# Unread matmuls beside the projections of an audio-tower kernel

**Trace summary.** The page is one execution under the profiler, slowest core; times in us unless marked ns, Lnnn a source line. Parts: engine busy times, 40 slices in busy tenths (PEclk is TensorE's granted clock), DMA queues, the critical chain, the costliest instruction groups (busy, mean ns, idle before and its releaser), DMA issues.

```text
span 340.4 us, 5623 instructions; the slowest of 8 cores (334.2 to 340.4 us)
## 1 busy us (share of the span) xinstructions
PE 298.4 (88%) x1763; PEld 229.1 (67%) x1763; DVE 216.2 (64%) x590; ACT 161.6 (47%) x466; POOL 147.8 (43%) x108
## 2 busy tenths in 40 slices
PE   1797999999999999479798899988997898999981
PEld 1585788788888888343676576766675676766760
DVE  0452999393966002397444787877887787876655
ACT  3305362403030002369338777767786687644562
POOL 1454913494940000340643584549443944534310
PEclk9999999999999999759655999999999999999997
DMA  7945014514011000001799999999999998964013
GB/s 179 276 92 199 0 21 173 193 23 172 12 54 30 4 0 2 2 0 33 223 245 267 291 288 299 272 286 315 293 272 292 294 297 257 260 198 123 1 28 96
DMA packets 44619, 54.10 MB, mean 159 GB/s; under 512 B 4247, under 2 KB 42486, under 8 KB 43182
## 3 DMA queue, kind: packets, MB, share of 16 engines
q1 hardware_dynamic: 44066, 53.48, 53.7%
q10 hardware_dynamic: 524, 0.25, 0.3%
HBM read 27.76 MB, written 18.86 MB: 137 GB/s over the span
## 4 chain that ended last, share of the span: by engine, by line
DMA 27%; PE 12%; DVE 5%; ACT 3%; issue 2%; SPq 1%; DVEq 0%; ACTq 0%
DMA scratch_scores<-raw_sb 19%; DMA bd<-scratch_scores 9%; PE o_p L1152 3%; PE o_p L1121 2%; ACT e_sb L1211 2%; PE e_p L1134 2%; DVE x_neg L1275 1%; DVE e_t L979 1%; PE raw_p L1092 1%; PE raw_p L1171 1%; PE s_p L1107 1%; SPq L1011 1%; DVE y L1289 1%; ACT raw_sb L1204 1%; PE raw_p L1164 1%
## 5 line engine op out<-in xcount | busy, mean ns | idle before, releaser
L1074 POOL TENSOR_TENSOR e_sb<-e_sb,inverse 128x504 f32<-128x504 f32 x64 | 65.8, 1028 | 68.6 <-DVE inverse L1264 66.2
L375 PE MATMUL gram_p<-x_parts 128*128 128x512 f32 x336 | 83.3, 356 | 0.0
L1211 ACT ACTIVATE e_sb<-x_neg,neg_max 128x252 f32<-128x252 f32 x128 | 63.5, 498 | 38.3 <-DVE neg_max L1275 37.2
L1152 PE MATMUL o_p<-e_t,v_sb 128*32 128x128 f32 x512 | 67.8, 276 | 8.8 <-DVE y L1292 5.2
L375 PEld LDWEIGHTS gram_p<-x_parts 128*128 128x128 f32 x336 | 62.9, 188 | 10.7 <-issue 0.9
L1152 PEld LDWEIGHTS o_p<-e_t,v_sb 128*32 128x32 f32 x512 | 51.1, 110 | 20.2 <-issue 15.6
L1275 DVE CUSTOM_DVE_ANT_0 x_neg<-s_p,bd 128x252 f32<-128x252 f32 x128 | 48.2, 414 | 25.2 <-DMA bd<-scratch_scores 20.1
L316 POOL TENSOR_TENSOR x_raw<-x_raw,m_rows 128x3200 f32<-128x3200 f32 (+2 forms) x6 | 43.8, 7303 | 42.2 <-DMA x_raw<-in_x_rest 31.9
L1134 PE MATMUL e_p<-ident,e_sb 128*128 128x128 f32 x256 | 43.3, 293 | 2.0 <-POOL e_sb L1074 2.0
L378 PE MATMUL gram_p<-x_parts 128*128 128x512 f32 x112 | 44.1, 394 | 0.0
L1204 ACT ACTIVATE raw_sb<-raw_p 128x272 f32<-128x272 f32 x112 | 37.5, 383 | 9.3 <-PE raw_p L1092 9.2
(11 more groups left out here) (173 smaller groups left out, 322.0 us busy)
## 6 DMA issues: line engine op xcount, KB each, us to landing
scratch_scores<-raw_sb SPq DMA_DIRECT2D x32, 544.0 KB, 7.7
bd<-scratch_scores SPq DMA_DIRECT2D x32, 504.0 KB, 5.7
x_raw<-in_x_rest SPq DMA_DIRECT2D x4, 1600.0 KB, 7.3
q_stack<-parts SPq DMA_DIRECT2D x24, 128.0 KB, 6.8
k_stack<-parts SPq DMA_DIRECT2D x24, 128.0 KB, 6.8
x_raw<-in_x_rest SPq DMA_DIRECT2D x1, 1536.0 KB, 12.3
x_in<-in_x_own SPq DMA_DIRECT2D x2, 512.0 KB, 11.2
x_raw<-in_x_rest SPq DMA_DIRECT2D x1, 768.0 KB, 7.2
```

Source lines behind the costliest of these rows:

```text
L375: nc.tensor.matmul(gram_p[bank][:, 0:2 * lags * s.D], high, data[:, t + lag:t + lag + lags, :, :].rearrange("p t a c -> p (t a c)"), start ...
L1074: nc.gpsimd.tensor_tensor(data, data, inverse[:, n % E_SLOTS, :].unsqueeze(2).to_broadcast([s.TT, 2, s.T]), ALU.mult).then_inc(normed, 1)
L1152: last = nc.tensor.matmul(o_p[rows, place:place + s.TT], v_sb[:, b, j, head // 2, cols], e_t[:, n % 2, c:c + s.TT], start=(j == 0), stop=( ...
L1211: nc.scalar.activation(e_sb[:, n % E_SLOTS, a, 0:s.T], x_neg[:, n % 2, a, :], ACT.Exp, scale=-1.0, bias=neg_max[:, n % 2, a:a + 1], accum_ ...
```

**Starting point.**

| | before |
|---|---|
| median of 3 runs (lowest to highest) | 342.02 us (341.76 to 343.97) |
| profiled execution, its own time | 342.24 us |
| its span, slowest core (core 2); all cores | 340.4 us; 334.2 to 340.4 us |
| mean granted TensorE clock, core 2 | 0.938 |
| TensorE busy | 298.4 us (88%) |
| VectorE, ScalarE, GpSimd busy | 216.2, 161.6, 147.8 us |
| chain that ended last: DMA, TensorE, VectorE, ScalarE | 27%, 12%, 5%, 3% of the span |

**Reference program.**

```python
h = relu(batchnorm(conv1d(x, W, context=5) + b))   # moments over all 64 x 252 frames
z = layernorm(h)
q, k, v = z @ Wq + bq, z @ Wk + bk, z @ Wv + bv    # 8 heads of 16
p = pos_emb @ Wp + bp
raw = (q + bias_v) @ p.T                           # then shifted relative to the query
attn = softmax((q + bias_u) @ k.T * scale + rel_shift(raw) * scale)
h = h + (attn @ v) @ Wo + bo
h = h + layernorm(h)
```

**Change tried.** The fillers multiply an identity by part of `y` (float32, 512 or 256 columns) into a PSUM bank that a later matmul overwrites; nobody reads the result. Three of 512 columns stand at the start of TensorE's program in the second block, one of 256 behind each transposition of h, one of 256 behind the first transposition back, and two of 512 at the end, behind a wait for the last cuts of the queries.

```diff
         def _(pe):
+            def keep_busy(columns):
+                nc.tensor.matmul(k_p[0][:, 0:columns], ident[:, :], y[:, 0:columns], start=True, stop=True)
+
...
+            for _ in range(3):
+                keep_busy(s.NP)
             for n in range(s.PAIRS):
                 turn_h(n)
+                keep_busy(s.TP)
             for n in range(s.PAIRS):
                 turn_xn(n)
+                if n == 0:
+                    keep_busy(s.TP)
                 if n:
                     project(QUERIES, n - 1)
             project(QUERIES, s.PAIRS - 1)
 
             for n in range(s.PAIRS):
                 project(KEYS, n)
+            pe.wait_ge(high_cut[QUERIES], s.PAIRS)
+            pe.wait_ge(low_cut[QUERIES], s.PAIRS)
+            for _ in range(2):
+                nc.tensor.matmul(q_p[0][:, 0:s.NP], ident[:, :], y[:, 0:s.NP], start=True, stop=True)
```

**Forecast.** Bound by the chain from moments to h, VectorE statistics and casts, then a stretch where half-clock TensorE and DMA both look full. Delay +3 less 2.5 kept gave about +0.5 us: 342.5 us, range 338.8 to 345.5.

**Effect.** The kernel now needs 0.57% more time.

The change made the kernel slower by a little over half a per cent: 344.71 us against 342.12 us in the median of 11 runs each. The ratio is 1.0057, with a 95% interval of 1.0029 to 1.0085, so about 2 us.

The account below looks back on a forecast made before the run.

Parts of the forecast that it names:

- the clock is already at half when h is first turned: Projection block's start: clock at 0.50 after 3.58 us idle; first three fillers need 5.1 us at half clock, perhaps 4.5.
- The first transposition of h was forecast 3.3 us later: Head of the projection block: the first three fillers put turn_h(0) 3.3 us later.
- VectorE's statistics have no slack, little is given back, and the raw scores start 3 us later: Behind turn_h(0): statistics wait for it, faster transposes give little back, casts and raw scores start about 3 us later.
- the last two fillers hide in the wait for the query stack: Ahead of the raw scores: the last two fillers, 1.7 us together, cost nothing because TensorE waits there anyway.
- the raw-score stretch goes to full clock and that about 4 us come off TensorE there: Raw-score stretch, at 0.50 before: four blocks of value projections, about 8 us, take 4 us less at full clock.
- 2.5 us of these 4 would be kept: Raw-score stretch: with DMA share 1.02 and a 7.64 us store following, only 2.5 us counted as kept.
- The prediction's strongest way to a faster kernel: Clock rises early or never falls: delay 1.4 us, 5 us gained before first scores, 338.4 us; faster by over 1%: 0.24.
- The rival that a second fall of the clock costs the time: Follow-up experiments' rival: clock falls again to 0.50 when TensorE runs ahead and waits; without first three fillers, 344 us or more.

**Why the time came out so, and which step of the prediction failed.**

The main cause is the delay at the front. The three fillers at the head of the projection block are in TensorE's program order ahead of the first transposition of h, and the clock was at half when they began (on core 6 it fell 0.5 us into them). They took 4.4 to 5.5 us, depending on the core, and put that transposition 3.85 us later (8.70 against 4.85 us behind the first of the last moment matmuls). 1.5 us came back in the stage behind it, so the raw scores started 2.4 us later, and the kernel took about 2 us more. Without these three fillers alone the ratio to before was 0.9995; with six of them it was 1.0155, as the raw scores started 5.2 us late; with the first fillers moved to where TensorE had been idle (four of them there, for the three) it was 0.9953, as they started 1.5 us early.

Step by step, what was predicted and what was found:

- That the clock is already at half when h is first turned, so that the first fillers run at half clock: right. On all eight cores before, it stood at 0.50 from 141 to 145 us. The first transposition of h was forecast 3.3 us later; it was 3.85 in the median, 3.1 on the core where the clock rose earliest under the fillers.
- That VectorE's statistics have no slack, little is given back, and the raw scores start 3 us later: half right. 2.4 us were measured, as 1.5 of the 3.85 us came back: the full clock took the stage from 21.5 to 20.05 us.
- That the last two fillers hide in the wait for the query stack: right. With them alone the raw scores started at 26.06 us, against 26.38 before.
- That the raw-score stretch goes to full clock and that about 4 us come off TensorE there: right. From the first raw score to the first scores took 10.4 us in place of 14.3.
- That 2.5 us of these 4 would be kept: this is the step that failed. With the last two fillers alone, the ratio was 1.0011 (0.9983 to 1.0039); 2.5 us would have been 0.993. The prediction weighed how full the DMA engines were and took 2.5 us as gain all the same. In the runs the transfers' times hang on when the raw scores start, and not on how fast TensorE goes behind that. The first pair of loads of `bd`, the scores that come back shifted from HBM, goes out 6.6 us behind the first raw score before and 6.7 with the change; it needs only the first eight groups stored and landed, and these are made within the first 2 us at either clock. The second pair goes out 18.9 us behind it before and 18.8 with the change, and there SyncE's order, stores, keys and queries without a pause, is what places it. TensorE's 3.8 us were spent in waiting: VectorE waited 1.8 to 4.7 us for `bd` at its first step on the eight cores, where before it had waited about 1 us for the scores on five of them and about 2 us for `bd` on three.

What sets the pace from there to the end is not shown by a run. SyncE's order alone isn't it: with the loads of one head's keys moved behind a store the second pair of loads went out 2.3 us earlier, and the kernel still took 1.0053 of the time before (1.0019 to 1.0087). What the DMA engines can move fits all that was measured. In all eight kernels their share is 0.96 to 1.01 on every core in the 110 us that begin 10 us behind the first raw score, at about 290 GB/s, so a later start of the stores is a later end, and earlier scores only wait. No run changed the bytes that are moved, so this stays likely and untested.

So the sum should have been +2.4 and next to nothing back, about +2 us, where +0.5 was forecast. The forecast had the side right, and the measured 344.71 us lies within its range. That is in part luck: the gain was put about 2 us too large and the delay 0.6 us too long, which took part of it back, and the range, nearly 7 us wide, held the rest.

The prediction's strongest way to a faster kernel was that the clock rises early or never falls, with a delay of 1.4 us at the front and 5 us gained before the first scores. It rose under the fillers, but when most of the delay was already there. Where it held at 1.00 up to the first transposition, with the fillers moved into the idle stretches ahead of it, the kernel was faster, by 1.6 us (0.0047 of 342.1). The 5 us before the first scores were there then (35.4 against 40.7 us behind the first of the last moment matmuls), but VectorE then waited 2.2 to 4.5 us for `bd` at its first step, on every core.

The rival that a second fall of the clock costs the time (to 0.50, between 174 and 178 us on the eight cores, when TensorE had run ahead) is refuted: the fall is there without the first three fillers too, and that kernel is as fast as before. What stays open is a small remainder, up to about 1 us, that the last two fillers may be worth when the raw scores start early.

The Trainium skill, page "TensorE: Matmul & The Clock Gate", section "HAM oscillation — how this bites in real kernels", says that a TensorE which waits for a DMA between bursts is throttled again and starts the next burst cold. The trace after agrees with the cold start and only in part with the cause. On core 0 the scores behind the 3.71 us wait for the first step behind `bd` began at 0.50, and the clock was back at about 192 us; but it had fallen at about 174.8 us, 1.5 us before that wait began, when TensorE had been busy 1.71 of 2 us with no gap longer than 0.81 us. Only on cores 2 and 5 did it fall inside that wait. The windows of TensorE alone (busy us (instructions), clock, DMA share, GB/s):

```profile
172.00:174.00 2.00, 1.71 (x11) 1.00 0.94 244
174.00:176.00 2.00, 1.43 (x8) 0.69 0.71 147
176.00:178.00 2.00, 0.26 (x1) 0.50 0.90 221
...
190.00:192.00 2.00, 1.81 (x11) 0.54 1.06 371
192.00:194.00 2.00, 1.43 (x11) 1.00 1.17 304
```

So clock that is bought for a stretch in which TensorE isn't the last to arrive buys a wait. What took the clock away again was not separated.

**What to carry to other kernels.**

A filler belongs where its engine idles and nothing in its own queue is waited for. Here fillers behind the last real instruction ahead of the gap, while the clock was still up, kept it at 1.00 and gave 0.9953 of the time; at the head of the work behind the gap they ran at half clock in front of that work and gave 1.0057. Before paying for clock in a stretch, look which wait ends last there: here the second loads of the shifted scores kept their distance from the start of the stretch, 18.9 us at half clock and 18.8 at full. And a delay ahead of a long transfer-bound part isn't absorbed by it if the transfers themselves start later: 5.2 us of later start cost 5.3 us (0.0155 of 342.3).

**What was not expected of the hardware.**

Busy time in the record did not by itself bring the clock back. Before, on core 2, TensorE shows 2.00 us busy in each 2 us from 164 to 176 us, and the clock, which fell in the first of them, stays at 0.50 until about 188.6. In the projections on the same core it had risen at about 154.4 us, behind two stretches of 2 us with 1.86 and 2.00 us busy. There the work was projections and transpositions over 128 rows, the other stretch mixes raw matmuls over 64 rows with value projections; which difference counts was not tried.

Whether the clock falls in front of the raw scores was a matter of the core: without the last two fillers, six cores fell and two stayed at 1.00 in one execution, behind the same program and an idle of about 2 us.
